# Context attention: the LayerNorm row scaling moved from VectorE to ScalarE, in other slots of the turn

**Profiler page.** How to read it: one execution, slowest core, us unless ns; L and a number is a source line. 1 busy time by engine, 2 the same in 40 slices (tenths; PEclk the granted TensorE clock), 3 DMA queues, 4 the chain that set the end, 5 groups by cost and what they waited for, 6 DMA issues and landing times. The chain is left out here.

```text
span 2678.8 us, 40715 instructions
## 1 busy us (share of the span) xinstructions
PE 2359.8 (88%) x16307; PEld 1553.5 (58%) x16348; DVE 1442.3 (54%) x1746; ACT 1061.0 (40%) x1227; POOL 603.7 (23%) x204
## 2 busy tenths in 40 slices
PE   7359999999999986798999877999978999999989
PEld 6235555555555543344445425766656788888867
DVE  4345565665655554477677766787753222222235
ACT  3324444444544532344455543444432222222222
POOL 0004545554646544000000002233220000000000
PEclk9679999999999988899999997999988999999999
DMA  8711010110110011111111112222213000000036
GB/s 243 182 34 38 12 46 18 38 46 10 46 41 15 25 44 63 60 44 52 47 47 53 43 63 61 70 84 71 99 68 114 32 31 31 31 31 31 16 143 219
DMA packets 102030, 163.73 MB, mean 61 GB/s; under 512 B 17012, under 2 KB 39540, under 8 KB 99118
## 3 DMA queue, kind: packets, MB, share of 16 engines
q1 hardware_dynamic: 95934, 150.82, 17.5%
q10 hardware_dynamic: 6000, 11.54, 1.1%
HBM read 112.63 MB, written 49.71 MB: 61 GB/s over the span
## 5 line engine op out<-in xcount | busy, mean ns | idle before, releaser
L1047 DVE TENSOR_REDUCE att_mx<-att_sn 128x2 f32<-128x1024 f32 x256 | 313.7, 1226 | 170.4 <-PE att_sn L854 168.1
L959 ACT ACTIVATE att_num<-att_st 128x2048 f32<-128x2048 f32 x128 | 240.5, 1879 | 147.1 <-PE att_st L842 90.3
L766 POOL TENSOR_TENSOR att_es<-att_es,att_num 128x2048 f32<-128x2048 f32 x64 | 293.0, 4578 | 15.6 <-ACT att_num L959 9.4
L762 POOL TENSOR_TENSOR att_es<-att_num 128x2048 f32<-128x2048 f32 x32 | 146.0, 4561 | 388.9 <-PE att_pj L824 343.8
L2405 ACT ACTIVATE rec_ga<-rec_g,rec_bg 128x512 f32<-128x512 f32 x84 | 57.1, 687 | 307.8 <-PE rec_g L2306 307.8
L2306 PE MATMUL rec_g<-weights_a_h,row_weights_h 128*128 128x512 f32 x384 | 153.5, 400 | 13.6 <-ACT rec_ga L2405 11.1
L854 PE MATMUL att_sn<-att_kh,att_qh 32*128 32x512 f32 x512 | 128.5, 498 | 38.2 <-DVE att_mx L1047 38.2
L2306 PE MATMUL rec_g<-weights_a_l,row_weights_h 128*128 128x512 f32 x384 | 152.2, 396 | 0.0
L2306 PE MATMUL rec_g<-weights_a_h,row_weights_l 128*128 128x512 f32 x384 | 151.9, 396 | 0.0
L1360 PE MATMUL ffn_h<-ffn_xqt,ffn_w 128*128 128x512 bf16 x486 | 119.4, 389 | 28.1 <-DVE ffn_hs L1615 21.2
L1615 DVE TENSOR_TENSOR ffn_hs<-ffn_h,ffn_fb 128x1024 f32<-128x1024 f32 x64 | 78.1, 1220 | 118.6 <-PE ffn_h L1360 109.2
(11 more groups left out here) (383 smaller groups left out, 5690.1 us busy)
## 6 DMA issues: line engine op xcount, KB each, us to landing
rows<-in_x SPq DMA_DIRECT2D x16, 1024.0 KB, 5.4
rows<-x SPq DMA_DIRECT2D x16, 1024.0 KB, 5.2
rows_b<-in_fside_BxSxS SPq DMA_DIRECT2D x8, 1024.0 KB, 7.6
heads<-att_o SPq DMA_DIRECT2D x32, 256.0 KB, 2.3
weights_b_l<-heads SPq DMA_DIRECT2D x8, 1024.0 KB, 5.4
x<-ffn_xr SPq DMA_DIRECT2D x32, 256.0 KB, 2.0
xat_xr<-x SPq DMA_DIRECT2D x8, 1024.0 KB, 5.3
x<-xat_xr SPq DMA_DIRECT2D x8, 1024.0 KB, 4.3
```

The costliest lines, as they stand in the source:

```text
L762: pool.tensor_tensor(ES[:], E[0][:], E[1][:], ALU.add).then_inc(s_sum, 1)
L766: pool.tensor_tensor(ES[:], ES[:], E[k][:], ALU.add).then_inc(s_sum, 1)
L959: act.activation(E[k][:], st_ps[:], ACT.Exp, scale=SCALE).then_inc(s_exp, 1)
L1047: dve.tensor_reduce(MX[c % 2][:, m // 2, 2 * DH * (m % 2):2 * DH * (m % 2) + DH + 1:DH], sn_ps[:], AX, ALU.max, negate=True).then_inc(s_ma ...
```

**Old kernel.**

| what | value |
|---|---|
| median of 3 runs | 2679.94 us (2677.76 to 2680.05) |
| profiled execution, its own time | 2680.58 us |
| its span in the profile | 2678.8 us |
| one turn of this stage (1764.00 to 1810.00) | 46.00 us |
| of it TensorE matmuls busy | 41.65 us |
| VectorE busy | 36.98 us |
| ScalarE busy | 20.52 us |
| GpSimd busy | 14.85 us |
| granted TensorE clock in that turn | 1.00 |

**Reference program.**

```python
def _layernorm(x, axis=-1, eps=1e-05):
    m = jnp.mean(x, axis=axis, keepdims=True)
    v = jnp.var(x, axis=axis, keepdims=True)
    return (x - m) / jnp.sqrt(v + eps)

x = x + jnp.tanh(g_xattn[1]) * _L1_xattn_ref(_layernorm(x, axis=-1), ctx_1024, ctx_1024, ...)

# in _L1_xattn_ref(Q, K, V, ...)
q = _split_heads(Q @ Wq.T + bq, N_HEAD)
score = jnp.einsum('bhqd,bhkd->bhqk', q, k) / jnp.sqrt(jnp.float32(d_k))
attn = jax.nn.softmax(score, axis=-1)
out = jnp.einsum('bhqk,bhkd->bhqd', attn, v)
return out.transpose(0, 2, 1, 3).reshape(B, S, H * dh) @ Wo.T + bo
```

**Change tried.** VectorE no longer writes the normalised rows. It computes one column per tile, shift = -mean x rstd, in group 2, and ScalarE computes rows x rstd + shift: tile 0 at the end of slot 1 and tile 1 at the end of slot 2 of group 3, and tiles 2 and 3 at the end of slot 1 of the next turn's group 0. Ahead of the first turn ScalarE scales all four tiles of element 1. A semaphore `s_norm` tells TensorE and the load of the next rows that the tiles are written. The scaling of the first element for the stage that follows, in the last turn, stays on VectorE.

```diff
+    NORM = (((3, 1), (0,), 2), ((3, 2), (1,), 2), ((0, 1), (2, 3), 1))
...
-            sp.wait_ge(s_dve, 2 * ln.DVE_N)
+            sp.wait_ge(s_norm, 2 * T)
             load_x(2)
...
                 if kind == "x":
-                    pe.wait_ge(s_dve, (b + 1) * ln.DVE_N)
+                    pe.wait_ge(s_norm, (b + 1) * T)
...
+            def normalised(b, tiles):
+                if tiles[0] == 0:
+                    act.wait_ge(s_dve, b * ROWS_N + ROWS_N)
+                    if not (isinstance(b, int) and b == 0):
+                        act.wait_ge(made["x"], b * C)
+                for t in tiles:
+                    act.activation(XN[:, t, :], X[:, t, :], ACT.Identity, bias=shift[:, t:t + 1],
+                                   scale=ln.rstd[:, t:t + 1]).then_inc(s_norm, 1)
...
                     if probabilities:
                         taken_out(*probabilities, j)
+                    for at, tiles, ahead_by in NORM:
+                        first = isinstance(b, int) and b < 1 and ahead_by == 1
+                        if (c, j) == at and not first and not (isinstance(b, int) and b + ahead_by >= B):
+                            normalised(b + ahead_by, tiles)
...
             def ahead():
                 for task in AHEAD:
                     job(-1, task)
+                normalised(1, range(T))
...
                 else:
                     me.done = 2 * T + 1
-                    dve.wait_ge(made["x"], b * C)
-                    ln.scale(dve, b, me)
+                    dve.wait_ge(ln.s_rstd, b + 1)
+                    if not (isinstance(b, int) and b == 0):
+                        dve.wait_ge(s_norm, b * T)
+                    me.inc(dve.scalar_tensor_tensor(shift[:], ln.mv[:, :, 0], -1.0, ln.rstd[:], ALU.mult, ALU.mult))
...
-                    if not last and j == 3 and c in (1, 3):
-                        normalise(b + 2, c // 2)
+                    if not last and (c, j) in ((1, 3), (2, 3)):
+                        normalise(b + 2, c - 1)
```

More of the change, by code:

```diff
@@ L1809, in context_attention_pass @@
         ln = LayerNorm(ps, X, XN)
+        shift = ps.sb("shift", [P, T])
+        ROWS_N = 2 * T + 2
+        s_norm = ps.sem("norm")
         s_ident, s_cols, s_act0, s_pool = (ps.sem(n) for n in ("ident", "cols", "act0", "pool"))
@@ L1905, in _ @@
             with sp.Fori(0, B - 3) as i:
-                sp.wait_ge(s_dve, (i + 3) * ln.DVE_N)
+                sp.wait_ge(s_norm, (i + 3) * T)
                 load_x(i + 3)
@@ L1909, in _ @@
             turn(B - 2, False, False)
-            sp.wait_ge(s_dve, B * ln.DVE_N)
+            sp.wait_ge(s_norm, B * T)
             sp.wait_ge(s_store, 17)
@@ L2023, in _ @@
         def _(act):
+            act.sem_inc(s_norm, T)
             act.wait_ge(s_cols, 48)
@@ L2096, in _ @@
         def _(dve):
-            dve.sem_inc(s_dve, ln.DVE_N)
+            dve.sem_inc(s_dve, ROWS_N)
             dve.sem_inc(ln.s_var, 1)
@@ L2133, in normalise @@
             def normalise(b, part, first=False):
-                me = Steps(s_dve, b, ln.DVE_N)
+                me = Steps(s_dve, b, ROWS_N)
                 if part == 0:
```

**After the run.** New time over old: 1.0054, so slower.

The changed kernel takes 2693.15 us (median of 6 runs, 2690.73 to 2695.60), the kernel before 2678.85 us (6 runs, 2674.69 to 2682.02). The ratio is 1.0054, with a 95% interval of 1.0041 to 1.0066: slower by 14 us.

A forecast was written before the change was run, and what follows sets the result against it. The prediction took TensorE to bound the stage for most of a turn, waiting for other engines around its end. Six turns gave 3.6 us and four first scalings 0.5 once: 2679.9 + 4.1, about 2684.0 us, range 2677.0 to 2690.0.

The forecast's parts named there:

- six turns, each priced at a clock of 1.00: At the turn ends: waits summed to about 0.6 us per turn, 3.6 us in six, with no term for the clock.
- Scores of the last group, behind the shift that waits for GpSimd: Last group: VectorE stands still some 3 us for GpSimd's power, so the scores slip by about 0.3 us.
- Attention matmuls, behind the scaling between the copies: Last group, slot 2: a scaling between two probability copies adds 0.6 us to TensorE's path.
- Scores that waited for VectorE's subtraction: Turn end: TensorE's 0.62 us wait for the subtraction should vanish in six turns.
- Column transposes, behind the two scalings: Next turn's slot 1: two scalings add 1.2 us on ScalarE, mostly paid by earlier exponentials, leaving about 0.3 us.
- The four scalings ahead of the first exponentials: Ahead of the first turn: four scalings on ScalarE may cost 0.5 us once.
- the price of a scaling: ScalarE: each scaling was priced as the 128x512 query copy, 0.67 us, less overlap.
- The other outcome that the prediction named: Transposes and splits: freed VectorE saves 1 us per turn, ending at 2674 us; faster by over 0.2% had chance 0.13.

**Why the prediction was wrong.**

**The main cause: one scaling between two copies, and the falls of the TensorE clock behind it, which the prediction did not have.** ScalarE scales tile 1 of the rows between the last two copies of probabilities, and TensorE's wait for these copies at the turn end grows from 0.95 to 1.65 us. At four of six turn ends the granted clock then fell to 0.50 for about 3 us, and each fall cost 1.6 us, 6.4 us in all; the longer wait itself cost 0.7 us per turn, 3.5 in the five turns between the turn ends. The waits for the shift and for the two scalings ahead of the column transposes, less what the freed VectorE gave back, make the other 3.5 of the 13.4 us that these turns grew by. With the scaling of tile 1 one slot later, and nothing else altered, no turn end fell and the kernel took 4.3 us more than the kernel before (2681.87 us) in place of 14.3. With the two scalings ahead of the column transposes moved instead, four of six still fell (2683.11 us). One spare scaling between these copies in the kernel before, with nothing of the change, made three of six turn ends fall and took it to 2682.58 us, from 2677.57. In the traces of the changed kernel, of that with the two scalings moved and of that with the spare scaling, where the wait is about 1.65 us, 11 of 18 turn ends fell; in the three traces where it is about 0.95 us, none of 18 did. Why the other seven did not fall is open, and so is whether such a wait does the same without a scaling on ScalarE in it.

The Trainium skill, "TensorE: Matmul & The Clock Gate", section "What's actually happening", has an engine that was idle go to half its clock and activity release it again. The trace agrees on the two levels, 1.00 and 0.50, and shows it here behind 1.65 us of idle time.

**The step that failed: six turns, each priced at a clock of 1.00.** The prediction summed waits, 0.6 us per turn, 3.6 us in six, and 0.5 us once, 4.1 us in all; the stage grew by 15.5. It read a wait as worth its length and had no term for the clock behind it: that term measured 6.4 us. The waits themselves were put too low as well, at 3.6 us where 7.0 were measured.

**Term by term, in a turn without a fall:**

- Scores of the last group, behind the shift that waits for GpSimd: 0.3 us foreseen, 0.37 measured (0.53 to 0.90 from the transposes of probabilities to the scores). Right, and off by little.
- Attention matmuls, behind the scaling between the copies: 0.6 foreseen, 0.70 measured (0.95 to 1.65).
- Scores that waited for VectorE's subtraction: 0.62 to be given back, 0.69 measured. Right in size; but the wait was counted at six turn ends, and before the change it stands at five, not at the first.
- Column transposes, behind the two scalings: net 0.3 foreseen, 0.77 measured (the first transposes 1.30 later, of which 0.53 came back before the third). Here the size was off.
- Together 0.6 foreseen and 1.16 measured, and 2.4 in the first turn: 7.0 us in the five turns between the turn ends, in place of 3.6 in six.
- The four scalings ahead of the first exponentials: 0.5 foreseen. VectorE's first sums wait 2.08 us for the exponentials, 1.29 before, 0.79 more. They start 25.89 us behind the first column transposes, 25.73 before, only 0.16 more, but TensorE's mean clock in that stretch was 0.74 after and 0.71 before, so the cost is not settled.

A part of the sizes was the price of a scaling. It was taken from the query copy, 0.67 us, which has a bias per partition but a constant scale. The scaling has both per partition, and took 0.81 us, a pair of them 1.51. The Trainium skill, "ScalarE: Activation LUTs", section "What ACT_TABLE_LOAD costs", states 186 ns, 0.833 ns per element and some 93 ns for each such operand; an estimate from that page is 186 + 427 + 186, about 0.80 us. The trace agrees with its 0.81.

**The other outcome that the prediction named, faster at 2674 us because a freed VectorE shortens TensorE's waits, was false of this kernel but right on the mechanism.** With the shift and three of the scalings moved so that the three added waits are gone, and all four tiles still on ScalarE, a turn took 1.21 us less than before, and the kernel 2673.15 us, against 2677.57. VectorE's 8.08 us were worth freeing. In the kernel before, four such scalings take VectorE 1.92 us ahead of the first turn, where GpSimd is idle, and 8.08 us next to GpSimd's work. The Trainium skill, "SBUF — State Buffer", section "SBUF: two separate sides", tells of a port pair that the two share by an exclusive lock; these two times fit that, and no run here separated it.

**What to carry to other kernels.**

Where work moves to another engine, look at each copy that the bound engine is waiting for and put nothing between it and what comes ahead of it: the same instruction one slot later, where its engine waited for TensorE anyway, left the wait at 0.95 us. When a change lengthens an idle stretch of TensorE, price the clock as well as the wait, and read the granted clock in short stretches behind the gap, since the mean over the kernel hardly shows it (0.949 before, 0.946 after). Price an instruction by a row with the same kinds of operands, not only the same shape.

**What the runs showed of the hardware.**

- The granted clock fell behind idle stretches of 1.65 us at the turn ends, though not each time: 11 of 18. With 0.95 us in the same place there was no fall in 18. TensorE is busy in this stage otherwise: in the kernel before, with matmuls for 41.65 us in a stretch of 46.00.
- The length of one idle stretch does not decide alone. In the last two turns of the six traces, an idle stretch of 1.26 us was followed by a fall within 2.2 us in 4 of 12 cases. One of 2.1 to 3.3 us in the last turn went with a fall, at its end or within 2 us of it, in 6 of 6, in the kernel before too.
- A fall does not cost the same everywhere: 1.6 us up to the next attention matmuls in the changed kernel, 1.07 us in the kernel before with the spare scaling, where 0.53 us came back at the column transposes.
- A ScalarE instruction on 128x512 took 0.81 us with scale and bias per partition, and 0.68 us on the mean with a bias alone; the second also reads a matmul result and not rows.
